# Turning a matrix on TensorE in 128x128 blocks, or each block as two 64-pixel turns on two row halves

### Which function is being tuned?

```python
out = jax.nn.relu(group_norm(conv(x, w1), gn1_scale, gn1_bias))
om = conv(out, w_off, pad=1) + b_off[None, :, None, None]
off_x, off_y, mask = om[:, :9], om[:, 9:18], jax.nn.sigmoid(om[:, 18:])
py, px = grid_y[None] + off_y, grid_x[None] + off_x          # 9 taps per pixel
sampled = bilinear_sample(out, py, px) * mask[:, None]
out = jnp.einsum('bckhw,ock->bohw', sampled, w2.reshape(w2.shape[0], w2.shape[1], 9))
out = jax.nn.relu(group_norm(out, gn2_scale, gn2_bias))
out = group_norm(conv(out, w3), gn3_scale, gn3_bias)
return jax.nn.relu(out + x)
```

### What does the change do?

Each turn of a 128x128 block becomes two turns: target pixels 0 to 63 lie on the partitions 0 to 63, target pixels 64 to 127 on the others, and each half is turned by the 64x64 identity of its row half. Half 0 goes to the first bank of the slot, half 1 to the second. The copy gathers both halves from the two banks, with runs of 64 elements, into the same `g_cols` layout. The order of all work, the waits and the slots are as before.

```diff
                     for k in range(PER_SLOT * j, PER_SLOT * j + PER_SLOT):
                         for q in range(NQ):
-                            at = P * (NQ * (k - PER_SLOT * j) + q)
-                            mm = nc.tensor.transpose(slot[slot_of[j]][:, at:at + P],
-                                                     g_rows[i % 3][:, k, ROWS_Q * q:ROWS_Q * q + ROWS_Q, :], ident)
+                            at = CB * (NQ * (k - PER_SLOT * j) + q)
+                            for r in range(HALVES):
+                                mm = nc.tensor.transpose(
+                                    slot[slot_of[j]][:, BANK * r + at:BANK * r + at + CB],
+                                    g_rows[i % 3][rows(r), k, ROWS_Q * q:ROWS_Q * q + ROWS_Q, :],
+                                    ident[rows(r), CB * r:CB * r + CB])
                     mm.then_inc(turned, 1)
...
                     per = PER_SLOT * NQ
-                    nc.scalar.activation(g_cols[t][h][:, per * j:per * j + per, :],
-                                         slot[(1, 2, 0)[j]][:, 0:per * P].rearrange("p (k n) -> p k n", k=per),
-                                         ACT.Copy).then_inc(g_copied, 1)
+                    src = slot[(1, 2, 0)[j]][:].rearrange("p (r n) -> p r n", r=HALVES)[:, :, 0:per * CB]
+                    dst = g_cols[t][h][:, per * j:per * j + per, :]
+                    nc.scalar.activation(dst.rearrange("p k (r n) -> p k r n", r=HALVES),
+                                         src.rearrange("p r (k n) -> p k r n", k=per), ACT.Copy).then_inc(g_copied, 1)
```

### Where does the old version spend its time?

How to read it: one execution, slowest core, us unless ns; L and a number is a source line. 1 busy time by engine, 2 the same in 40 slices (tenths; PEclk the granted TensorE clock), 3 DMA queues, 4 the chain that set the end, 5 groups by cost and what they waited for, 6 DMA issues and landing times.

```text
span 101.0 us, 1884 instructions
## 1 busy us (share of the span) xinstructions
PE 84.4 (84%) x750; PEld 61.2 (61%) x750; DVE 65.0 (64%) x178; ACT 54.8 (54%) x96; POOL 5.0 (5%) x10
## 2 busy tenths in 40 slices
PE   5989998994699999999998899999846959698400
PEld 2344664562699999999987799556322438284100
DVE  1135389999599926950004953498689795857970
ACT  5003564999979219929997002540547154453770
POOL 7401100000000000000000120000000000000000
PEclk9999999999669999999999999999999999999985
DMA  2999400000000000000000000000000000000056
GB/s 24 316 342 313 184 0 0 0 6 0 0 0 0 6 0 0 6 6 0 0 0 0 6 0 0 0 0 6 0 0 0 0 0 0 0 6 3 0 187 229
DMA packets 3273, 4.15 MB, mean 41 GB/s; under 512 B 256, under 2 KB 2688, under 8 KB 3264
## 3 DMA queue, kind: packets, MB, share of 16 engines
q1 hardware_dynamic: 2992, 3.76, 11.5%
q10 hardware_dynamic: 272, 0.26, 0.7%
HBM read 2.98 MB, written 1.05 MB: 40 GB/s over the span
## 4 chain that ended last, share of the span: by engine, by line
PE 52%; ACT 23%; DVE 18%; issue 3%; DVEq 0%; ACTq 0%
PE acc L438 13%; PE slot L427 11%; ACT g_cols L658 6%; PE slot L318 6%; PE acc L553 5%; PE slot L458 4%; ACT v_sb L629 3%; DVE g_cols L964 3%; PE acc L329 3%; ACT g_cols L743 3%; ACT hats L622 2%; PE slot L354 2%; ACT hats L620 2%; ACT pad L712 2%; DVE hats L809 1%
## 5 line engine op out<-in xcount | busy, mean ns | idle before, releaser
L838 DVE TENSOR_TENSOR g_rows<-hats 128x2304 f32<-128x2304 f32 x8 | 20.3, 2553 | 3.9 <-PE slot L427 3.8
L658 ACT ACTIVATE g_cols<-slot 128x768 f32<-128x768 f32 x24 | 17.5, 835 | 6.8 <-PE slot L427 6.8
L427 PE MATMUL slot<-consts_sb,g_rows 128*128 128x128 f32 x144 | 18.5, 291 | 2.2 <-ACT v_sb L647 2.0
L427 PEld LDWEIGHTS slot<-consts_sb,g_rows 128*128 128x128 f32 x144 | 17.2, 151 | 3.2 <-ACT v_sb L647 2.3
L438 PE MATMUL acc<-g_cols,v_sb 128*64 128x128 f32 x288 | 17.3, 275 | 0.0
L438 PEld LDWEIGHTS acc<-g_cols,v_sb 128*64 128x64 f32 x288 | 15.6, 137 | 0.9 <-issue 0.7
L318 PE MATMUL slot<-zeros 128*128 128x512 bf16 x53 | 14.7, 413 | 1.2 <-DVE zeros L762 1.2
L318 PEld LDWEIGHTS slot<-zeros 128*128 128x128 bf16 x53 | 5.2, 106 | 6.9 <-issue 2.6
L778 DVE TENSOR_SCALAR var<-slot 128x1 f32<-128x1 f32 x4 | 1.1, 286 | 10.0 <-PE slot L337 10.0
L712 ACT ACTIVATE pad<-g_cols 64x256 bf16<-64x256 int8 x8 | 3.3, 417 | 4.8 <-DVE g_cols L964 4.7
L354 PE MATMUL slot<-feat,woff_sb 128*64 128x256 f32 x36 | 4.7, 385 | 0.0
(11 more groups left out here) (122 smaller groups left out, 127.4 us busy)
## 6 DMA issues: line engine op xcount, KB each, us to landing
out<-g_cols SPq DMA_DIRECT2D x4, 256.0 KB, 2.3
x_sb<-x SPq DMA_DIRECT2D x3, 256.0 KB, 4.3
wq_sb<-wq SPq DMA_DIRECT2D x1, 484.5 KB, 6.6
woff_sb<-woff SPq DMA_DIRECT2D x1, 288.0 KB, 5.7
w_sb<-w SPq DMA_DIRECT2D x1, 288.0 KB, 5.9
x_sb<-x ACTq DMA_DIRECT2D x1, 256.0 KB, 3.3
w_sb<-w SPq DMA_DIRECT2D x1, 256.0 KB, 6.8
consts_sb<-consts SPq DMA_DIRECT2D x1, 232.0 KB, 5.7
```

Source lines behind the costliest of these rows:

```text
L427: mm = nc.tensor.transpose(slot[slot_of[j]][:, at:at + P], g_rows[i % 3][:, k, ROWS_Q * q:ROWS_Q * q + ROWS_Q, :], ident)
L658: nc.scalar.activation(g_cols[t][h][:, per * j:per * j + per, :], slot[(1, 2, 0)[j]][:, 0:per * P].rearrange("p (k n) -> p k n", k=per), A ...
L838: tt(g_rows[i % 3][:], hats[:, t, h, 1].unsqueeze(3).to_broadcast([P, TAPS, H, W]), hats[:, t, h, 0].unsqueeze(2).to_broadcast([P, TAPS, H ...
```

### What were the times without the change?

| | us |
|---|---|
| median of 3 runs | 103.17 (102.76 to 103.23) |
| the profiled execution, its time | 102.77 |
| its span in the profile | 101.0 |

### What was predicted before the run?

TensorE was taken to bound the three stretches of turns, with PSUM copies also bounding the last. Savings of 1.8, 1.2 and 0.4 us sum to about 3.4 us, giving 99.9 us, range 98.7 to 102.4.

### Did it help?

Run time went down by 2.6%.

The changed kernel takes 100.51 us (median of four, 100.35 to 100.59) where the kernel before took 103.20 us (102.76 to 103.44): a ratio of 0.974, 95% interval 0.971 to 0.978, or 2.7 us less. The forecast was 99.9 us, so the way is right and the size came out at about 80% of it. The profiled executions, 102.77 and 100.35 us, differ by 2.40 us in span (101.0 to 98.6).

What follows compares the result with a forecast made beforehand.

Steps and rivals of the forecast that it cites:

- an earlier product of the kernel: Row-half product on L398: two 64x128 loads start together, 0.19 us for both, one alone 187 ns; four end in 0.30 us.
- the halves stream beside each other too: Turns of row halves: taken to stream as they load, so a turn costs 57 to 60 ns instead of 113.
- the three stretches of turns: Where the sampling matrix is turned: TensorE bounds all three, PSUM copies also the last; sum about 3.4 us saved.
- First stretch (units 0 to 2): Turns from 26.06 us: sixth copy ends near 30.3 us, last six turns near 30.7 instead of 32.47; 1.8 us saved.
- Second stretch (units 3 and 4): Turns from 36.55 us: three free slots, then copies set the pace; 2.85 us instead of 4.08, 1.2 us saved.
- the form (first slot, three copies, last slot): Turns of units 3 and 4: 0.35 + 3 x 0.714 + 0.35 = 2.85 us.
- Last stretch (units 5 to 7): Nine copies stay the chain; only the first slot comes earlier, 0.35 instead of 0.84 us after the product; 0.4 us saved.
- The copy's new form: Copies out of PSUM: assumed to keep their time; 0.1 us more on some 18 chained copies would take 1.8 us back.
- The forecast's way to be slower: TensorE, idle in half of each turn stretch, at 0.50 clock for one 4.1 us product: about 103.9 us; slower, chance 0.13.

### Why the forecast had the right direction and was 0.6 us too large

**The main cause of the gain.** A 128x128 turn took 113 ns; as two half turns on different partitions it takes 62 ns within a slot and 70 ns on average over long stretches, since the two load and stream beside each other. The number that shows it: with both halves put on the same 64 partitions, and count, shapes and banks as they were, a block took 129 ns at full clock, and the turns of units 3 and 4 took 4.65 us instead of 3.42. That kernel took 108.17 us instead of 100.58, but most of this is clock that it lost: an estimate of 5.8 us, from a product of 6.15 us instead of 4.08 and 84 half turns in 9.22 us, where 84 x 65 ns are 5.5. The forecast took the overlap from an earlier product of the kernel whose weight loads on two row halves started together (two in 0.19 us, one alone 187 ns), and that reading held; that the halves stream beside each other too was an assumption, and it held as well. The Trainium skill says in TensorEngine Tiling (Array Packing), Key Properties, that different tiles can execute weight loads and matmuls in parallel, and names under Theoretical Speedup up to 2x where a dimension is at most 64. The traces agree with 113 / 62 = 1.8 within a slot and 113 / 70 = 1.6 on average.

**Where the rest of the saving went.** Over 144 blocks TensorE could save some 6 us (113 less 70 ns each), but the stretches of turns became only 1.91 us shorter between the two profiles. Nine of ScalarE's copies of six blocks take 6.43 us, 0.714 us each, before and after. In the last nine slots they were the chain before and are it still. With half of each copy left out the changed kernel took 96.84 us and the kernel before 102.46: the same change is then worth 5.6 us, against 2.5 us with whole copies, in executions that mostly had lost the clock. So it turned a stretch bound by TensorE into one bound by the copies, as forecast. The Trainium skill, TensorEngine Tiling (Array Packing), PSUM Bottleneck, says that tiling speeds up TensorE but not the evacuation of PSUM; that is what these two runs show.

**Which steps of the sum were mis-sized.** The forecast was 1.8 + 1.2 + 0.4 = 3.4 us for the three stretches of turns; the two profiles show 0.97 + 0.66 + 0.28 = 1.91 us.

- *First stretch (units 0 to 2), 1.8 forecast, 0.97 measured.* The forecast let the last six blocks be turned in 0.35 us behind the sixth copy, as if at full clock. They took 0.96 us, since the clock was still at 0.50, and so the stretch was 5.11 us instead of 6.41, not 4.64. The sampling product behind it also began at 0.50 and took 4.41 instead of 4.08 us. Before, the clock was at 1.00 from 30 us. With filler products that kept the clock up, the last slot took 0.63 us behind the sixth copy, that product 4.08 us again and the changed kernel 100.16 us.
- *Second stretch (units 3 and 4), 1.2 forecast, 0.66 measured.* The form (first slot, three copies, last slot) was right, with 2.23 us for the copies instead of 2.14. But a slot takes 0.54 to 0.59 us on the chain, not 0.35: its six pairs of half turns start 62 ns apart, and the last one needs 223 ns until the copy may start, 5 x 62 + 223 = 533 ns. The forecast had put this end at nothing, and it counts twice: 0.54 + 2.23 + 0.59 and short gaps are 3.42 us, not 2.85.
- *Last stretch (units 5 to 7), 0.4 forecast (0.49 by its own terms, 0.84 less 0.35), 0.28 measured.* The same term once: 0.56 us to the first copy instead of 0.35.

**What made up for it was luck.** The three stretches fell short by 1.5 us, the time only by 0.6. In the profiled pair 0.49 us came ahead of the turns, at a convolution that waits for the inputs (1.62 us on the chain before, 1.11 after). In the other profiles of this study the turns started anywhere from 25.7 to 26.4 us, with the changed kernel itself once at 26.4; nothing ties this part to the change. Another 0.3 us lie between the difference of the spans, 2.40, and that of the medians, 2.7.

**The copy's new form cost nothing.** The forecast assumed it. Nine copies took 6.43 us in both, although the new ones gather runs of 64 elements from two banks.

**The forecast's way to be slower** was a clock lost over a whole sampling product, 4.1 us. In the measured kernel the loss was 0.33 us of one product. But a loss of this kind is possible: in the kernel with both halves on the same rows, the clock stayed at 0.50 for 13 us, and that product took 6.15 us. TensorE wasn't idle there, as the forecast had feared, but busy without a gap.

**What the 2.7 us depend on.** The kernel before has two groups of executions on two more chips: 101.0 us at a mean granted clock of 0.98 and more, and 103.1 us at about 0.97. In the profile of the second kind, with 0.967, the clock was at 0.50 from 26.0 to 29.4 us, just behind the 2 us wait ahead of the turns. That takes 3.4 x 0.5 / 101 = 0.017 off the mean, and 0.967 + 0.017 = 0.984 is the mean of the first group (0.983 to 0.988). So the first group is most likely the one without this loss; no trace of it was kept. The changed kernel took 100.58 us and never showed more than 0.969. So it is worth 2.5 us where the kernel before loses the clock and 0.4 us where it doesn't. With fillers holding the clock in both, it is 1.2 us in the traces from the first turn behind the wait to the last of the nine copies, and 1.5 us by the medians (101.67 to 100.16). By these figures, of the 2.40 us between the two profiles 1.2 us are turns that are cheaper at full clock, 0.7 us come on top because the clock was lost in both, and 0.49 us are the wait for inputs. The faster turns matter more at half clock, as 42 turns took 6.41 us before with the clock lost and 5.09 us with it kept. These 1.3 us are not the whole 2.1 us between the two groups; the rest isn't shown, nor why the clock is lost in one execution and not in the next. It wasn't tried whether both halves could go to the same PSUM bank.

### What carries over to other kernels?

A block that is turned whole can be cheaper as two instructions on two row halves, if neighbours in TensorE's order alternate between them; look in the trace for loads of row halves that start together before relying on it. Then count at once what paces the slots behind it, here the copies, and add the time from the last start to its end wherever a consumer waits for a whole slot. When a clock step lies in the stretch that changes, compare executions by their granted clock, since the same edit was worth 0.4 or 2.5 us here.

### What did the runs show of the hardware that was not expected?

- Six half turns of one row half followed by six of the other are done in 0.71 us, twelve alternating ones in 0.54, twelve on one row half in 0.91: part of the overlap survives without alternation.
- Half turns that use only the partitions 0 to 63 kept TensorE busy without a gap from 26 to 35 us and the granted clock stayed at 0.50 all the while (1.2 GHz); it rose to 1.00 (2.4 GHz) in the 40th us, some 4 us into a product on all rows. With whole turns of 128x128, which began at 26.06 us, it rose in the 30th us with nothing but turns running. With alternating half turns and half of each copy left out, which began at 25.81 us, it rose in the 29th us, also with nothing but turns running; in the changed kernel's profile it rose in the 32nd us, inside the product. What decides this, these runs don't show.
- Half turns on one row half cost a little more than their share: 65 ns each for 64 columns, where a turn of 128 columns on all rows took 113 ns.
